# Wide attention: maximum's rows padded to the tile size of the products, four score banks, one pair of maximum banks, values in two half groups

### What does this kernel compute?

```python
q = (x @ Wq).reshape(B, L, H, DH)          # H, KV, DH = 16, 4, 64; B * L is one sequence of 2048
k = (x @ Wk).reshape(B, L, KV, DH)
v = (x @ Wv).reshape(B, L, KV, DH)
...
q = q * cos + _rotate_half(q) * sin
k = k * cos + _rotate_half(k) * sin
qg = q.reshape(B, L, KV, G, DH)            # G = 4
scale = DH ** (-0.5)
attn = jnp.einsum('bqkgd,bskd->bkgqs', qg, k) * scale
attn = jax.nn.softmax(attn, axis=-1)
out = jnp.einsum('bkgqs,bskd->bqkgd', attn, v).reshape(B, L, H * DH)
return out @ Wo
```

### Which lines change?

- `m_rows` gets a width of 64 partitions per head (`slice(64 * (j % 2), ...)`) instead of two; the rows that hold no maximum are zeroed once by GpSimd, and TensorE waits for that too. It is filled by four transfers per unit instead of two.
- The ring of the scores gets four banks, the maxima two. Both banks of a pair of maxima are signalled together and reduced by one instruction of VectorE; the next pair of maxima waits for it.
- The values of a step are made in two half groups, heads 0 and 1 behind the first pair of scores, heads 2 and 3 at the end of the step. The heads are taken in the order 0, 1, 2, 3.
- The keys lie as `[P, 2, 2, S]`: a projected tile is written in one piece of 128 partitions, and its two halves are sent crosswise by transfers.
- In the projection, GpSimd makes the low part of every fourth query tile.

```diff
--- before.py
+++ after.py
@@ -715,18 +714,18 @@
         block = ctx.enter_context(nc.Block())
 
-        def places(t, q_part, k_part):
-
+        def place(t, q_part, k_part):
             n, c = tiles[t]
             at = slice(c * CW, (c + 1) * CW)
-            if n < QJ:
-                return [(slice(0, P), q_part[:, n, at])]
-            low, high = slice(0, 64), slice(64, P)
-            return [(low, k_part[low, 2 * (n - QJ), at]), (high, k_part[high, 2 * (n - QJ) + 1, at])]
-
-        def parts_through(t):
-
-            return sum(1 if n < QJ else 2 for n, c in tiles[:max(t, 0)])
+            return q_part[:, n, at] if n < QJ else k_part[:, n - QJ, 0, at]
+
+        def pool_takes(t):
+
+            return t >= K_TILES and t % 4 == 3
+
+        def lows(t, by_pool):
+
+            return sum(pool_takes(k) == by_pool for k in range(max(t, 0)))
 
         @block.sync
@@ -734,12 +733,12 @@
             sp.dma_start(cos[:, :], rope[0]).then_inc(tables_in, 16)
             sp.dma_start(sin[:, :], rope[1]).then_inc(tables_in, 16)
-            sp.wait_ge(high_ready, parts_through(K_TILES))
-            sp.wait_ge(low_ready, parts_through(K_TILES))
+            sp.wait_ge(high_ready, K_TILES)
+            sp.wait_ge(low_ready, lows(K_TILES, False))
             for part in (k_hi, k_lo):
-                for g in range(2 * KJ):
-                    own, other = (slice(0, 64), slice(64, P)) if g % 2 == 0 else (slice(64, P), slice(0, 64))
-                    sp.dma_start(part[other, g, :], part[own, g, :]).then_inc(twin_in, 16)
+                for n in range(KJ):
+                    sp.dma_start(part[64:P, n, 1, :], part[0:64, n, 0, :]).then_inc(twin_in, 16)
+                    sp.dma_start(part[0:64, n, 1, :], part[64:P, n, 0, :]).then_inc(twin_in, 16)
             sp.wait_ge(twin_in, 16 * 4 * KJ)
 
@@ -767,8 +766,7 @@
             for t in range(len(tiles)):
                 act.wait_ge(value_ready, t + 1)
-                for rows, dst in places(t, q_hi, k_hi):
-                    nc.scalar.copy(dst, value[rows, t % R, :]).then_inc(high_ready, 1)
+                nc.scalar.copy(place(t, q_hi, k_hi), value[:, t % R, :]).then_inc(high_ready, 1)
 
         @block.vector
@@ -808,9 +806,10 @@
 
             def low(t):
-                for k, ((rows, high), (rows, dst)) in enumerate(zip(places(t, q_hi, k_hi), places(t, q_lo, k_lo))):
-                    dve.wait_ge(high_ready, parts_through(t) + k + 1)
-                    nc.vector.tensor_tensor(dst, value[rows, t % R, :], high, ALU.subtract).then_inc(low_ready, 1)
+                if not pool_takes(t):
+                    dve.wait_ge(high_ready, t + 1)
+                    nc.vector.tensor_tensor(place(t, q_lo, k_lo), value[:, t % R, :], place(t, q_hi, k_hi),
+                                            ALU.subtract).then_inc(low_ready, 1)
 
             for t in range(len(tiles)):
@@ -821,11 +820,21 @@
         @block.gpsimd
         def _(pool):
+            def low(t):
+                pool.wait_ge(high_ready, t + 1)
+                nc.gpsimd.tensor_tensor(place(t, q_lo, k_lo), value[:, t % R, :], place(t, q_hi, k_hi),
+                                        ALU.subtract).then_inc(pool_low_ready, 1)
+
             for t in range(len(tiles)):
                 pool.wait_ge(turned_done, t + 1)
-                after(pool, low_ready, parts_through(t - R + 1))
+                after(pool, low_ready, lows(t - R + 1, False))
+                after(pool, pool_low_ready, lows(t - R + 1, True))
                 nc.gpsimd.tensor_tensor(value[:, t % R, :], by_cos[:, t % R, :], by_sin[:, t % R, :],
                                         ALU.add).then_inc(value_ready, 1)
+                if t and pool_takes(t - 1):
+                    low(t - 1)
+            if pool_takes(len(tiles) - 1):
+                low(len(tiles) - 1)
 
 
@@ -839,10 +848,8 @@
     PV_LAG = 2
     SLOTS = 3
-    M_BANKS = 3
-    S_BANK, S_BANKS = 3, 3
+    S_BANK, S_BANKS = 2, 4
     O_BANK = 6
-    J_ORDER = (0, 1, 3, 2)
     SUM_STEP, INVERT_STEP, SCALE_STEP, Y_STEP = 2, 5, 7, 9
     with ExitStack() as ctx:
@@ -860,7 +867,7 @@
         max_parts = sb("max_parts", [P, 32], F16)
         max_rows = sb("max_rows", [32, 2, P], F16)
-        m_rows = sb("m_rows", [P, 2, CW], F16)
+        m_rows = sb("m_rows", [P, 2, 2, CW], F16)
         sums = sb("sums", [P, 4, CW])
         sum_sb = sb("sum_sb", [P, CW])
...
@@ -923,8 +930,9 @@
                 sp.wait_ge(ring_taken, entry["turn", u, 0] + 1)
                 for part in range(2):
-                    sp.dma_start(m_rows[part:P:32, u % 2, :],
-                                 max_rows[part * 16:part * 16 + 16, u % 2, :]).then_inc(rows_in, 16)
+                    for b in range(2):
+                        sp.dma_start(m_rows[part:P:64, u % 2, b, :],
+                                     max_rows[part * 16 + 8 * b:part * 16 + 8 * b + 8, u % 2, :]).then_inc(rows_in, 16)
 
             def put_sums(u):
@@ -940,6 +948,7 @@
                                  inv_dram[u, j, :].partition_broadcast(64)).then_inc(inverse_in, 16)
 
+            sp.wait_ge(consts_set, 3)
             put_rows(0)
             for u in range(UNITS):
@@ -951,37 +960,40 @@
             PRODUCTS = ((q_hi, k_hi), (q_lo, k_hi), (q_hi, k_lo))
 
+            def key_at(key, g, j, first, n):
+
+                rows = slice(64 * (j % 2), 64 * (j % 2) + 64)
+                return key[rows, g // 2, (g + j) % 2, first:first + n]
+
             def max_pair(p, j0):
                 g, c, i = unit_of(p)
                 qt, kc = i // CH, i % CH
-                for t in (0, 1):
-                    after(pe, max_taken, 4 * p + j0 + t - M_BANKS + 1)
+                after(pe, max_taken, 2 * p + j0 // 2)
                 for k, (q, key) in enumerate(PRODUCTS):
-                    for t in (0, 1):
-                        j = J_ORDER[j0 + t]
+                    for j in (j0, j0 + 1):
                         rows = slice(64 * (j % 2), 64 * (j % 2) + 64)
-                        mm = nc.tensor.matmul(psum[:, (4 * p + j0 + t) % M_BANKS, :],
+                        mm = nc.tensor.matmul(psum[:, j % 2, :],
                                               q[rows, 2 * g + j // 2, c * CW + qt * P:c * CW + qt * P + P],
-                                              key[rows, g, kc * CW:kc * CW + CW], start=k == 0, stop=k == 2)
-                        if k == 2:
-                            mm.then_inc(max_ready, 1)
+                                              key_at(key, g, j, kc * CW, CW), start=k == 0, stop=k == 2)
+                mm.then_inc(max_ready, 1)
 
             def claim(key):
                 after(pe, ring_taken, entry[key] - S_BANKS + 1)
 
             def score_pair(s, j0):
                 g, c, kt = unit_of(s)
-                for j in J_ORDER[j0:j0 + 2]:
+                for j in (j0, j0 + 1):
                     claim(("score", s, j))
                 for k, (q, key) in enumerate(PRODUCTS):
-                    for j in J_ORDER[j0:j0 + 2]:
+                    for j in (j0, j0 + 1):
                         rows = slice(64 * (j % 2), 64 * (j % 2) + 64)
-                        nc.tensor.matmul(psum[:, bank(("score", s, j)), :], key[rows, g, kt * P:kt * P + P],
+                        nc.tensor.matmul(psum[:, bank(("score", s, j)), :], key_at(key, g, j, kt * P, P),
                                          q[rows, 2 * g + j // 2, c * CW:c * CW + CW], start=k == 0, stop=False)
-                for j in J_ORDER[j0:j0 + 2]:
-                    rows = slice(32 * j, 32 * j + 2)
-                    nc.tensor.matmul(psum[:, bank(("score", s, j)), :], row_unit[rows, :], m_rows[rows, s // TT % 2, :],
-                                     start=False, stop=True).then_inc(ring_ready, 1)
+                for j in (j0, j0 + 1):
+                    rows = slice(64 * (j % 2), 64 * (j % 2) + 64)
+                    nc.tensor.matmul(psum[:, bank(("score", s, j)), :], row_unit[rows, :],
+                                     m_rows[rows, s // TT % 2, j // 2, :], start=False,
+                                     stop=True).then_inc(ring_ready, 1)
 
             def turn(u):
@@ -989,16 +1001,17 @@
                                     ident16[:, :]).then_inc(ring_ready, 1)
 
-            def pv(s):
+            def pv(s, j0):
                 g, c, kt = unit_of(s)
-                pe.wait_ge(ring_taken, entry["score", s, J_ORDER[3]] + 1)
+                pe.wait_ge(ring_taken, entry["score", s, j0 + 1] + 1)
                 if kt == 0:
                     after(pe, o_copied, 2 * (s // TT))
-                for j in range(4):
+                for j in (j0, j0 + 1):
                     at = 64 * (j % 2)
                     mm = nc.tensor.matmul(psum[at:at + 64, O_BANK + j // 2, :], v_all[:, kt, 64 * g:64 * g + 64],
                                           probs[:, 4 * (s % SLOTS) + j, :], start=kt == 0, stop=kt == TT - 1)
-                mm.then_inc(pv_done, 1)
+                if j0 == 2:
```

(38 more changed lines are left out.)

### What did one profiled run look like?

One profiled execution on the slowest core, in us unless ns is written; L12 is line 12 of the kernel. 1 busy time (PEld: TensorE's weight loads), 2 busy tenths in 40 slices (PEclk: granted clock), 3 DMA queues, 4 the chain that ended last, 5 costly groups with the idle time before them and its releaser, 6 DMA issues. The chain is left out here.

```text
span 4691.3 us, 77238 instructions
## 1 busy us (share of the span) xinstructions
PE 3973.4 (85%) x30202; PEld 1332.7 (28%) x30202; DVE 3305.4 (70%) x4169; ACT 2735.1 (58%) x4923; POOL 1045.1 (22%) x793
## 2 busy tenths in 40 slices
PE   5888894688888777999999999999789688888687
PEld 2222232222222322222222222222244222222332
DVE  5999964399999177666666666666221399999288
ACT  2999992269999522444444444444323279999455
POOL 1000000100000042444344444444412100000055
PEclk6999996779999888999999999999989789999898
DMA  2000000110000010000000000000021100000030
GB/s 61 2 4 4 5 2 4 57 16 4 2 5 5 8 47 6 6 6 6 6 10 6 6 6 6 10 6 6 10 73 36 40 10 5 5 2 5 4 80 29
DMA packets 54348, 71.38 MB, mean 15 GB/s; under 512 B 20176, under 2 KB 32096, under 8 KB 53344
## 3 DMA queue, kind: packets, MB, share of 16 engines
q1 hardware_dynamic: 54000, 66.58, 5.4%
HBM read 55.41 MB, written 8.00 MB: 14 GB/s over the span
## 5 line engine op out<-in xcount | busy, mean ns | idle before, releaser
L627 DVE TENSOR_REDUCE att_tile_max<-psum 128x2 f32<-128x1024 f32 x1536 | 1745.8, 1212 | 67.3 <-PE psum L489 67.2
L609 ACT ACTIVATE att_probs<-psum 128x512 f32<-128x512 f32 x3072 | 1630.5, 597 | 111.2 <-PE psum L501 75.2
L1088 ACT ACTIVATE att_probs<-psum,exp_scale 128x512 f32<-128x512 f32 x1024 | 648.4, 684 | 755.5 <-PE psum L983 710.0
L520 PE MATMUL psum<-att_probs,v_ext 128*32 128x256 f32 x12288 | 984.9, 393 | 29.2 <-ACT att_o_sb L594 29.2
L1121 DVE TENSOR_REDUCE att_tile_max<-psum 128x1 f32<-128x512 f32 x1024 | 659.3, 686 | 473.5 <-PE psum L963 473.5
L489 PE MATMUL psum<-k_all,q_all 24*128 24x512 f16 x3072 | 627.7, 405 | 210.4 <-DVE att_tile_max L627 185.0
L1113 POOL TENSOR_TENSOR att_sums<-att_sums,att_probs 128x512 f32<-128x512 f32 x448 | 569.9, 1293 | 585.3 <-ACT att_probs L1088 585.3
L501 PE MATMUL psum<-q_all,k_all 26*128 26x512 f16 x3072 | 676.5, 388 | 3.7
L999 PE MATMUL psum<-att_probs,att_v_all 128*64 128x512 f32 x2048 | 504.4, 614 | 0.0
L665 POOL TENSOR_TENSOR att_o_sb<-att_o_sb,att_inverse_all 128x512 f32<-128x512 f32 x48 | 59.5, 1272 | 1576.7 <-DMA att_inverse_all<-inv 1576.7
L489 PEld LDWEIGHTS psum<-k_all,q_all 24*128 24x128 f16 x3072 | 145.7, 91 | 892.8 <-DVE att_tile_max L627 840.8
(11 more groups left out here) (328 smaller groups left out, 3254.2 us busy)
## 6 DMA issues: line engine op xcount, KB each, us to landing
moe_gate<-gates_dram SPq DMA_DIRECT2D x64, 256.0 KB, 3.2
att_inverse_all<-inv SPq DMA_DIRECT2D x64, 128.0 KB, 2.9
moe_w<-in_l_w SPq DMA_DIRECT2D x24, 256.0 KB, 6.0
k_all<-k SPq DMA_DIRECT2D x36, 96.0 KB
q_all<-q SPq DMA_DIRECT2D x36, 96.0 KB
k<-proj_parts SPq DMA_DIRECT2D x12, 256.0 KB
q<-proj_parts SPq DMA_DIRECT2D x12, 256.0 KB
att_inverse_all<-inv SPq DMA_DIRECT2D x48, 64.0 KB
```

What stands on the lines that cost most here:

```text
L520: mm = nc.tensor.matmul(psum[32 * j:32 * j + 32, O_BANK, at], v_ext[:, kt, 4 * g + j, :], probs[:, 4 * (s % SLOTS) + j, at], start=kt == 0 ...
L609: nc.scalar.activation(probs[:, 4 * (s % SLOTS) + j, :], psum[:, bank(("score", s, j)), :], ACT.Exp, scale=float(8 ** -0.5) / HALF_SCALE * ...
L627: nc.vector.tensor_reduce(tile_max[:, (p // TT) % 2, j0:j0 + 2, i // CH, i % CH], psum[:, 2 * (n % 2):2 * (n % 2) + 2, :], AX.X, ALU.max). ...
L1088: nc.scalar.activation(probs[:, 4 * (s % SLOTS) + j, :], psum[:, bank(("score", s, j)), :], ACT.Exp, scale=exp_scale).then_inc(ring_taken, 1)
```

### What were the times without the change?

| what | before |
|---|---|
| time, median of 3 runs | 4688.14 us (4686.64 to 4690.13) |
| the profiled execution: time, span | 4693.13 us, 4691.3 us |
| mean granted TensorE clock over the span | 0.933 |
| busy over the span: TensorE, VectorE, ScalarE, GpSimd | 85%, 70%, 58%, 22% |
| projection of the third layer: VectorE from one query tile to the next | 1.80 us |
| the same stage: one GpSimd addition of 128x512 | 1.65 us |
| lead of the attention, full clock: from one step to the next (1831.05 to 1834.41) | 3.36 us |
| the same at the lower clock (1786.69 to 1791.57) | 4.88 us |
| steady stretch of the attention, 1850 to 3259 us: granted clock | 0.99 |

### Did it help?

The kernel now needs 0.54% less time.

The kernel after takes 4662.39 us (median of 5 runs, 4659.96 to 4666.76), the kernel before 4688.14 us (median of 5, 4686.07 to 4690.13). The ratio is 0.9946 with a 95% interval of 0.9932 to 0.9961: 26 us faster where 58 were forecast. The profiled execution has a span of 4662.8 us at a mean granted clock of 0.932, beside 4691.3 us and 0.933.

A forecast was written before the change was run, and what follows sets the result against it. TensorE was taken to set the pace in the wide attention's steady stretch, busy 1353.84 of 1409 us. Terms of 71 + 5 - 16 - 2 gave 58 us saved, hence 4630 us, range 4596 to 4668.

The forecast's parts named there:

- steady stretch: Wide attention's 237 steps with both kinds of product, paced by TensorE: net 0.30 us saved per step, 71 us in all.
- The single pair of maximum banks costs nothing here: Steady steps of the wide attention: scores and half the values, about 1.8 us, cover a reduction of 1.212 us.
- Padding: TensorE's steady step: each change of tile costs about 0.10 us; padding removes three per step, 0.30 us.
- TensorE's own step: Step inside a unit of the wide attention, 5.60 us before: net 0.30 us less from all parts of the change.
- entry and exit that the half values add: TensorE's steady step: splitting the values adds one entry and one exit, a cost of up to 0.25 us.
- the fourth score bank: TensorE's steady step: removes the 0.25 us lost before the second scores to exponentials that still hold a bank.
- The lead: 19 steps where nothing covers the reduction: 4.2 us a step for 3.36, some 16 us lost.
- The last steps: Steps behind the last maxima of the wide attention: about 5 us saved.
- The projection: Projection: VectorE loses work and GpSimd gains eight subtractions of 1.65 us, about even.
- the zeroing of the rows: Zeroing the padded rows of the maximum: adds about 2 us.
- The rival of less clock: Steady stretch: denser TensorE gets clock 0.93 instead of 0.99, adding 87 us, about 4717 us; chance of slower 0.09.

### Why was the prediction right in direction and wrong in size?

**The main cause.** The change was forecast to save 58 us and saved 26, because VectorE came into TensorE's loop. Two things met. First, in the new order VectorE adds up two heads while GpSimd adds up the other two: a pair of VectorE's additions took 2.35 us where it had taken 1.28. Second, the maxima have a single pair of banks, so TensorE's next maxima wait for a reduction that stands behind those additions. The loop of reduction, additions, reduction, handoff and maxima is 5.56 us and the usual step was 5.55 us, where TensorE's own work needs 5.25. Each half has its proof. With GpSimd's additions cut to 8 of 512 columns (the rest of those sums left out; one execution of each kernel) the new kernel's usual step fell to 5.25 us and its time to 4561 us, while the same cut left the old kernel's usual step at 5.60 us; by that pair of runs the collision took 65 of the 83 us that the change would have brought in the steady stretch. And with three banks for the maxima, each signalled and reduced by itself, and three for the scores put back, everything else as changed, the additions stayed at 2.36 us, the most frequent step was 5.25 us and the time 4579 us. The steady stretch then saved 77 us, where 71 were forecast and the whole change saved 17.5.

**"The single pair of maximum banks costs nothing here": the step that failed.** The prediction set 1.8 us of scores and half values against one reduction of 1.212 us. But VectorE does its work in order, and between two reductions stand two additions, which it did not put in the loop. With additions of 1.28 us the loop would have been about 4.5 us (an estimate) and harmless; with 2.28 us it was 0.3 us too long. Put at nothing, the single pair cost 59 us in the steady stretch (1384.6 us, and 1325.4 with three and three banks). The prediction also took the additions' duration as fixed, though the change moves when each engine starts them.

The Trainium skill, "SBUF — State Buffer", section "SBUF: two separate sides", says that VectorE with two inputs in SBUF and a GpSimd instruction that reads SBUF take a shared pair of ports as an exclusive lock, each for a whole instruction. The trace agrees: in the usual step of the new kernel VectorE's two additions took 0.68 and 1.75 us and GpSimd's 1.33 and 1.71, and VectorE's second, started at 2707.13 us, ended at 2708.88, 0.54 us behind the end of GpSimd's first (2708.34).

**Padding: right.** The forecast was that each entry to the maximum's rows costs about 0.10 us and that padding takes it away. The rows now start 0.21 us behind the last product, where they took 0.32. With the padding alone the old kernel's step fell from 5.60 to 5.39 us and its time by 1.4% (ratio 0.9863), more than with the whole change (0.9946); so the rest of the change, as a whole, cost time. The Trainium skill, "TensorEngine Tiling (Array Packing)", section "Key Properties", says that a change of tiling mode drains TensorE; the distances of 0.32 and 0.21 us agree with that.

**TensorE's own step: right in size, with one gain put down to the wrong part.** 0.30 us less than 5.60 were forecast, and 5.25 us was measured wherever VectorE did not hold it. The entry and exit that the half values add were put at up to 0.25 us, and that was sized well: the two halves take 2.02 us for 1.87, and one more entry takes 0.31 us for 0.22. But the forecast gave the 0.25 us of waiting for ScalarE to the fourth score bank. With three score banks put back the most frequent step was 5.25 us all the same, and TensorE's wait for ScalarE ahead of the scores, 121 us between 1900 and 3100 us in the old kernel and 98 with the padding alone, was 14. So the half values between the two pairs of scores covered that wait, and the bank that was taken from the maxima, was not needed for it.

**The lead: right in kind, a little small.** Here nothing covers the reduction: 4.29 us a step at full clock, for 3.36, as forecast (4.2). The 19 steps lost 20 us instead of 16, since more of them ran at the lower clock (5.57 us each; the granted clock of the lead was 0.72 for 0.81). With three banks for the maxima put back the lead took 66 us, for 95.

**The last steps: mis-sized.** Put down for 5 us, they saved 21.6. Without maxima between the scores, TensorE stood idle for ScalarE in each of these steps of the old kernel far longer than the 0.25 us of the steady step: 0.87 us. The padding alone took the step from 4.95 to 4.74 us, the whole change to 3.96, and it stayed at 3.96 with three score banks put back; so here too the half values between the scores, and not the fourth bank, covered the wait. The row of the old kernel that shows it:

```profile
3274.54 0.39 PE L979 MATMUL psum<-q_hi,k_hi 64*128 64x512 f16 x2 [0.87 <-ACT att_probs L1088]
```

**The projection: mis-sized.** "About even" turned into 9 us saved with the start of the attention. With the keys' tiles written in one piece, the eight intervals of 3.59 us between VectorE's tiles became 1.80 us each, 14 us less. Giving GpSimd the low part of every fourth query tile lost 3 us of that: seven times, two intervals of 1.80 us became 1.55 and 2.48. From the start of VectorE's last tile to the first reduction it takes 9.2 us for 7.0, as the 2 us for the zeroing of the rows had it.

**The rival of less clock: wrong here.** The granted clock of the steady stretch stayed at 0.99.

**Left open.** The steps at the borders of units became up to 0.84 us shorter and up to 1.65 us longer, and not all of them were taken apart. The longest change is the step behind the last maxima of a unit, from 5.60 to 7.25 us, and 5.66 with GpSimd's additions cut: an instruction of 16 columns took 1.20 us there for 0.17 beside a GpSimd addition, two slow additions followed, and TensorE waited 1.93 us. Which part of the change moved the additions of the two engines onto each other was not tried; with the padding alone VectorE's still ended (2708.01) about when GpSimd's began (2707.94). The number of maximum banks and the reduction of each bank by itself were put back together, not one by one, and the fourth score bank was not tried without the half values.

### What carries over to other kernels?

Before giving up a buffer between two engines, write down the whole loop through it, with everything that the other engine does in order between two takes, not only the take itself. Time each link as it will be at its new place: an addition of two SBUF tensors on VectorE took 0.68 us alone and up to 1.8 us beside one on GpSimd. Ask too what the buffer buys where it goes; here the fourth score bank bought nothing in the usual step. And when a change has several parts, weigh one alone; here the padding by itself gave more than the whole, and the padding, half values and new projection with the old banks gave 2.3% where the whole gave 0.5%.

### What did the runs show of the hardware that was not expected?

- Additions of 128x512 single-precision values from SBUF on VectorE and on GpSimd lengthen each other when they overlap: a pair went from 1.28 to 2.35 us on VectorE and from 2.49 to 3.00 us on GpSimd. A reduction from PSUM beside GpSimd's additions stayed at 1.21 us. How long an instruction is does not protect it: one of 128x16 with two inputs from SBUF went from 0.17 to 1.20 us.
- With VectorE's additions between the two reductions, a pause of TensorE of 3.62 us at the border of each unit was followed by products at the lower clock (0.61 us for 0.39; granted clock 0.50 from 2351 to 2356 us, 1.00 again from 2361), so the wait cost more than its own length. In the kernel after, a pause of 1.93 us at the same places was followed by products of 0.39 us, at full clock.
